# A decoder layer: softmax maxima copied once and repeated by GpSimd, first pass twelve heads ahead, heads paired in the value product

**Profiler page.** The page is one execution under the profiler, slowest core; times in us unless marked ns, Lnnn a source line. Parts: engine busy times, 40 slices in busy tenths (PEclk is TensorE's granted clock), DMA queues, the critical chain, the costliest instruction groups (busy, mean ns, idle before and its releaser), DMA issues.

```text
span 612.7 us, 11794 instructions
## 1 busy us (share of the span) xinstructions
PE 545.3 (89%) x4161; PEld 307.9 (50%) x4161; DVE 450.3 (74%) x1284; ACT 374.4 (61%) x689; POOL 126.8 (21%) x296
## 2 busy tenths in 40 slices
PE   4975888887788899999999999998899999999993
PEld 4753655665565555454544445464444444544441
DVE  3978777675777987887888788756567677776754
ACT  3542777776777888888888888886242342243220
POOL 1543123543434422202022020210100000000000
PEclk9977899998999999999999999999999999999997
DMA  8988868886433205153342509400622522413510
GB/s 186 215 194 169 226 139 180 193 189 188 116 73 63 65 16 136 33 105 73 72 102 42 118 19 155 112 2 23 200 75 85 164 66 91 155 51 111 152 35 17
DMA packets 45228, 67.43 MB, mean 110 GB/s; under 512 B 6450, under 2 KB 32218, under 8 KB 42458
## 3 DMA queue, kind: packets, MB, share of 16 engines
q1 hardware_dynamic: 42898, 62.55, 42.6%
q0 software_dynamic: 1280, 3.67, 2.1%
q10 hardware_dynamic: 992, 0.46, 0.3%
HBM read 55.39 MB, written 11.27 MB: 109 GB/s over the span
## 4 chain that ended last, share of the span: by engine, by line
PE 43%; issue 29%; ACT 14%; DVE 4%; SPq 4%; DMA 3%; POOL 1%; DVEq 0%; POOLq 0%; ACTq 0%
PE banks L773 14%; PE banks L754 9%; ACT q_region L1080 9%; PE banks L737 9%; ACT p_region L1069 3%; PE banks L789 3%; DMA qks_d<-kc_region 2%; ACT o_t L1075 2%; PE banks L799 1%; PE banks L757 1%; SPq L482 1%; PE banks L811 1%; PE banks L783 1%; DVE row_max L1256 1%; SPq L411 1%
## 5 line engine op out<-in xcount | busy, mean ns | idle before, releaser
L1069 ACT ACTIVATE p_region<-banks 128x512 f32<-128x512 f32 (+1 forms) x384 | 195.0, 567 | 42.2 <-PE banks L757 21.8
L1256 DVE TENSOR_REDUCE row_max<-banks 128x1 f32<-128x512 f32 x256 | 160.5, 681 | 32.9 <-PE banks L737 32.9
L1251 DVE CUSTOM_DVE_ANT_0 banks<-banks,mask_qk 128x256 f32<-128x256 f32 (+1 forms) x256 | 84.6, 385 | 33.5 <-PE banks L737 29.9
L1149 ACT ACTIVATE kc_region<-banks 128x512 f32<-128x512 f32 x64 | 38.2, 597 | 105.8 <-PE banks L967 105.8
L754 PE MATMUL banks<-q_region,kc_region 128*128 128x256 bf16 x512 | 96.8, 272 | 6.1 <-ACT p_region L1069 5.8
L737 PE MATMUL banks<-kc_region,q_region 96*128 96x512 bf16 x256 | 97.5, 381 | 0.9 <-DVE row_max L1256 0.9
L1438 DVE TENSOR_TENSOR kc_region<-kc_region,banks 128x512 f32<-128x512 f32 x64 | 43.9, 687 | 42.5 <-PE banks L970 30.2
L1080 ACT CAST q_region<-banks 32x1024 bf16<-32x1024 f32 x64 | 64.3, 1004 | 16.8 <-PE banks L783 15.6
L754 PEld LDWEIGHTS banks<-q_region,kc_region 128*128 128x128 bf16 x512 | 47.7, 98 | 45.1 <-ACT p_region L1069 17.5
L773 PE MATMUL banks<-p_region,v_cross 128*9 128x256 f32 x1024 | 67.1, 380 | 0.0
L954 PE MATMUL banks<-kc_region,ks_region 128*128 128x512 f32 x128 | 65.2, 593 | 0.0
(11 more groups left out here) (152 smaller groups left out, 807.1 us busy)
## 6 DMA issues: line engine op xcount, KB each, us to landing
kc_region<-wt_d SPq DMA_DIRECT2D x128, 128.0 KB, 3.0
kc_region<-kc_d SPq DMA_DIRECT2D x24, 384.0 KB
q_region<-qks_d SPq DMA_DIRECT2D x72, 64.0 KB
ks_region<-qks_d SPq DMA_DIRECT2D x24, 192.0 KB
q_region<-qc_d SPq DMA_DIRECT2D x72, 64.0 KB
qks_d<-kc_region SPq DMA_DIRECT2D x16, 192.0 KB, 5.9
kc_d<-prep_region SPq DMA_DIRECT2D x8, 384.0 KB, 8.0
kc_region<-in_k_plain SPq DMA_DIRECT2D x3, 896.0 KB
```

The source lines that it names most:

```text
L1069: nc.scalar.activation(probs[k.name][:, g % 2, h % G, at:at + size], pass2_bank(x, fill)[:, 0:size], ACT.Exp).then_inc(s.p_ready, 1)
L1149: nc.scalar.activation(silu_g[n % 2], banks[:, n % 2, :], ACT.Silu).then_inc(silu_ready, 1)
L1251: red = nc.vector.tensor_tensor_reduce(out=scores, in0=scores, in1=mask_qk[:].rearrange("p n k -> p (n k)")[:, 0:keys], scale=-1.0, scalar ...
L1256: red = nc.vector.tensor_reduce(row_max[:, j, h:h + 1], pass1_bank(x, fill)[:, at:at + keys], AX_X, ALU.max, negate=True)
```

**Old kernel.**

| what | value |
|---|---|
| median of three runs | 620.79 us |
| the profiled execution, its own time | 614.49 us |
| its span in the trace | 612.7 us |
| PE busy (matmul) | 545.3 us, 89% |
| DVE (VectorE) busy | 450.3 us, 74% |
| ACT (ScalarE) busy | 374.4 us, 61% |
| POOL (GpSimd) busy | 126.8 us, 21% |
| granted TensorE clock, mean | 0.975 |
| chain that ended last: PE, issue, ACT | 43%, 29%, 14% |

**Computes.**

```python
# x (8,256,128), ctx (8,512,128)
q, k, v = split(x @ W_qkv)                       # 16 heads of 8
attn = softmax(q k^T / sqrt(8) - slope[h] * |i - j|, causal)
x = layernorm(x + (attn v) @ W_out)
Q = x @ Wq + bq; K = ctx @ Wk + bk; V = ctx @ Wv + bv
x = layernorm(x + softmax(Q K^T / sqrt(8)) V @ Wo + bo)
scores = softmax(x @ classifier.T)               # 40 experts, top 6 of scores + bias, weights * 2.5
x = layernorm(x + sum_{e<32} w[e] * (silu(x Wg[e]) * (x Wu[e])) Wd[e] + x * sum_{e>=32} w[e])
```

**Modification.** ScalarE copies the turned maxima once, 32 x 256, into one of two small buffers, and GpSimd repeats them over four heads in the query stack. The first pass runs twelve heads ahead instead of eight. The users of the shared bank are placed two steps apart and wait for ScalarE's small copy, not for the repeated one; the query of the cross attention is made one batch later. A head of the first half and its partner of the second half are stored side by side with zeros between, so that a product with 18 value columns adds both into one half of a bank; outputs are copied once a batch and turned in four pieces instead of eight. ScalarE, not GpSimd, applies the norm of the rows, and the stores of rows and queries go to SyncE's queue, which now issues in the order of batches. The weights of the feed-forward part are turned from step 6 of the last batch, its first routing weights at step 13, and the first widened weights go to another buffer and wait for turned raw weights instead of the last exponential. The diff, cut:

```diff
+HALF = H // 2
+VPAIR = 3 * VW
...
-LEAD = 2 * G
+LEAD = 3 * G
+FFN_T = 6
...
-        v_self = sb("v_self", [P, B, NQT, H, VW])
-        v_cross = sb("v_cross", [P, B, NCT, H, VW])
+        v_self = sb("v_self", [P, B, NQT, HALF, VPAIR])
+        v_cross = sb("v_cross", [P, B, NCT, HALF, VPAIR])
...
+            def during(i, fin, far, gone):
+
+                if i == 0:
+                    for b in range(B):
+                        store_kc(b)
+                elif far:
+                    if far.kind.masked or far.b >= NBUF:
+                        load_keys(far)
+                    load_queries(far, range(TERMS))
+                if gone and gone.kind.masked:
+                    store_query(gone)
+                if 2 <= i < 2 + NBUF:
...
+                if 2 <= i < 2 + NBUF:
+                    if i == 2:
+                        sp.wait_ge(kc_stored, 16 * B)
+                        for n in range(PART_BUFS):
+                            sp.wait_ge(qk_stored[n], 16 * N_QK_STORES * len(range(n, B, PART_BUFS)))
+                    early = Batch(CROSS, i - 2)
+                    load_plain(early.n)
+                    load_keys(early)
...
-                        sp.wait_ge(sems["cross"].p_ready, B * CROSS.nb2)
+                        sp.wait_ge(wt_turned, 1 + 2 * NPAIR // 4)
...
+            def repeat_max(x, g):
+
+                k = x.maxima_put(g) - 1
+                pool.wait_ge(max_copied, k + 1)
+                nc.gpsimd.tensor_copy(q_stack[SEL0:P, x.n, G * g:G * g + G],
+                                      max_rows[k % 2][SEL0:P].unsqueeze(1).broadcast_to([SELN, G, S])).then_inc(max_put, 1)
...
+                nc.gpsimd.tensor_tensor(ln_shift[:], ln_shift[:], ln_rstd[:, 0:NQT], ALU.mult).then_inc(s.rstd_ready, 1)
...
+
+            def batch(now, fin, nxt, gone):
                 for t in range(H):
                     x, h = ahead(now, nxt, t)
                     if x and h % G == G - 1:
-                        split_max(x, h // G)
-                    if fin:
-                        if t == 11:
-                            norm_rows(fin)
-                            store_rows(fin)
-                        elif t == 15 and fin.kind.masked:
-                            split_query(fin)
+                        g = h // G
+                        split_max(x, g, x.maxima_put(g) - (1 if g == 2 else 2))
+                    if t == 1 and gone and gone.kind.masked:
+                        split_query(gone)
+                    elif t == 4:
+                        pool.wait_ge(sems[now.kind.name].max_ready, now.b * NG + 4)
+                        repeat_max(now, 2)
+                    elif t == 8:
+                        if nxt:
+                            pool.wait_ge(sems[nxt.kind.name].max_ready, nxt.b * NG + 1)
+                        else:
+                            pool.wait_ge(max_put, now.maxima_put(2))
+                        repeat_max(now, 3)
+                    elif t == 10 and fin:
+                        pool.wait_ge(max_put, now.maxima_put(3))
+                        row_factors(fin)
+                    elif t == 12 and nxt:
+                        pool.wait_ge(sems[nxt.kind.name].max_ready, nxt.b * NG + 2)
+                        repeat_max(nxt, 0)
+                    elif t == 13 and fin and fin.kind.masked:
+                        pool.wait_ge(max_put, nxt.maxima_put(0))
+                        add_bias(fin)
+                    elif t == 14 and nxt:
+                        if fin and fin.kind.masked:
+                            pool.wait_ge(sems["self"].res_ready, fin.b + 1)
+                        else:
+                            pool.wait_ge(max_put, nxt.maxima_put(0))
+                        repeat_max(nxt, 1)
...
+                late, m = g // 2, g % 2
                 if 0 in tiles:
                     if not k.masked and x.first and g == 0:
-                        pe.wait_ge(sems["self"].ot_ready, B * NG)
-                    after(pe, s.ot_ready, b * NG + g)
+                        pe.wait_ge(sems["self"].ot_ready, B)
+                    if g == 0:
+                        after(pe, s.ot_ready, b)
                     pe.wait_ge(s.p_ready, b * k.nb2 + (g + 1) * G * len(k.pairs))
                 for c in tiles:
                     at, kt, qs = k.cols[c]
                     for i in range(G):
-                        mm = nc.tensor.matmul(pv_bank[32 * i:32 * i + VW, 0:qs], values[:, b, kt, G * g + i],
+                        mm = nc.tensor.matmul(pv_bank[32 * i:32 * i + 2 * VW, m * S:m * S + qs],
+                                              values[:, b, kt, G * m + i, VW * late:VW * late + 2 * VW],
                                               probs[k.name][:, g % 2, i, at:at + qs],
-                                              start=(c == 0), stop=(c == k.nkt - 1))
+                                              start=(c == 0 and g == 0), stop=(c == k.nkt - 1 and g == NG - 1))
                 if k.nkt - 1 in tiles:
                     mm.then_inc(s.pv_full, 1)
...
-            def turn_outputs(x, j):
-                for g in range(NG):
-                    mm = nc.tensor.transpose(misc[:, g * P:(g + 1) * P], o_t[:, g, j * P:(j + 1) * P], ident[:])
+            def turn_outputs(x):
+                for j in range(NQT):
+                    for m in range(NG // 2):
+                        mm = nc.tensor.transpose(misc[:, (2 * j + m) * P:(2 * j + m + 1) * P],
...
-            def shared_bank(now, fin, nxt, t):
+            def shared_bank(now, fin, nxt, gone, t):
                 s = sems[fin.kind.name] if fin else None
-                if t == 1:
-
-                    pe.wait_ge(max_put, now.maxima_put(0))
-                    if now.kind.masked:
-                        after(pe, sems["self"].qc_ready, now.b)
+                if t == 0 and gone and gone.kind.masked:
+                    pe.wait_ge(sems["self"].xt_ready, gone.b + 1)
+                    cross_q(gone)
+                elif t == 2:
+                    if gone and gone.kind.masked:
+                        pe.wait_ge(sems["self"].qc_ready, gone.b + 2)
                     else:
-                        pe.wait_ge(sems["self"].qc_ready, B if now.first else B + 1)
-                    turn_max(now, 1)
-                elif t == 3 and fin:
-                    pe.wait_ge(s.ot_ready, fin.b * NG + NG)
-                    pe.wait_ge(max_put, now.maxima_put(1))
-                    turn_outputs(fin, 0)
+                        pe.wait_ge(max_copied, now.maxima_put(1))
+                    turn_max(now, 2)
                 elif t == 4 and fin:
-                    pe.wait_ge(s.att_ready, fin.b * NQT + 1)
-                    turn_outputs(fin, 1)
-                elif t == 5:
+                    pe.wait_ge(s.ot_ready, fin.b + 1)
+                    pe.wait_ge(max_copied, now.maxima_put(2))
+                    turn_outputs(fin)
+                elif t == 6:
                     if fin:
-                        pe.wait_ge(s.att_ready, fin.b * NQT + NQT)
+                        pe.wait_ge(s.att_ready, fin.b + 1)
                     else:
-                        pe.wait_ge(max_put, now.maxima_put(1))
-                    turn_max(now, 2)
-                elif t == 7 and fin:
-                    pe.wait_ge(max_put, now.maxima_put(2))
+                        pe.wait_ge(max_copied, now.maxima_put(2))
+                    turn_max(now, 3)
+                elif t == 8 and fin:
+                    pe.wait_ge(max_copied, now.maxima_put(3))
                     turn_att(fin)
-                elif t == 8 and fin:
+                elif t == 9 and fin:
                     pe.wait_ge(s.att_t_ready, fin.b + 1)
                     output(fin)
-                elif t == 10:
+                elif t == 11 and nxt:
                     if fin:
                         pe.wait_ge(s.y_added, fin.b + 1)
                     else:
-                        pe.wait_ge(max_put, now.maxima_put(2))
-                    turn_max(now, 3)
+                        pe.wait_ge(max_copied, now.maxima_put(3))
+                    turn_max(nxt, 0)
                 elif t == 13 and nxt:
-                    pe.wait_ge(max_put, now.maxima_put(3))
-                    turn_max(nxt, 0)
-                elif t == 14 and fin and fin.kind.masked:
-                    pe.wait_ge(max_put, nxt.maxima_put(0))
+                    pe.wait_ge(max_copied, nxt.maxima_put(0))
+                    turn_max(nxt, 1)
+                elif t == 15 and fin and fin.kind.masked:
+                    pe.wait_ge(max_copied, nxt.maxima_put(1))
                     turn_x(fin)
-                elif t == 15 and fin and fin.kind.masked:
-                    pe.wait_ge(s.xt_ready, fin.b + 1)
-                    cross_q(fin)
...
-                        elif t == 15:
+                        elif t == 13:
                             turn_weights(0)
...
-                nc.scalar.copy(o_t[:, g], pv_bank[:, 0:S]).then_inc(s.ot_ready, 1)
-
```

(135 more changed lines are left out.)

249 lines of the change are left out of this document (134 added, 115 removed).

**Estimate beforehand.** ScalarE's maxima copy was taken to bound the self batches, then GpSimd and TensorE together. Gains of 16 + 8 + 4 less 2.5, about 25 us, off 620.8 gave 595 us, range 581 to 611.

**Effect.** Faster: a run takes 3.3% less time than it did.

The changed kernel took 600.21 us, the median of four runs (596.69 to 601.07), against 620.84 us; the ratio is 0.9666, 95% interval 0.9626 to 0.9706. The forecast was 595 us in a range of 581 to 611. The two profiled executions differ by 14.1 us (612.7 and 598.6 us of span), less than the 20.6 us between the medians, as the profiled execution of the kernel before took 614.49 us, 6.3 us under the median of its kernel.

What follows compares the result with a forecast made beforehand.

Steps and rivals of the forecast that it cites:

- What bounded the self batches: Self batches, 18.17 us each: no engine full; every later user of the shared bank waits for ScalarE's 1.00 us maxima copy.
- What would remain, TensorE: Self batches after the change: TensorE's work, 79% of 18.17 us, remains at 14.3 us a batch.
- What would remain, GpSimd: Self batches: four repeats at 2.4 us each raise GpSimd from 8.1 to about 16 us a batch.
- The self stage as a whole: Eight self batches: some 16.2 us each, set by GpSimd and TensorE together; 2 us less each, 16 us.
- The cross batches: Cross batches, TensorE 96% busy: four fewer output turnings and fewer waits give about 1 us a batch, 8 us in all.
- Ahead of the feed-forward blocks: Before feed-forward: TensorE waits for widened weights, whose load takes 3.16 us; earlier routing saves some 4 us.
- The costs: Preparation and start: an added values copy per preparation batch and four more first-pass heads cost 2 to 3 us.
- The other side: Self batches: GpSimd repeats over 4 us; at 5 us, batches some 26 us, kernel about 665 us; slower chance 0.09.

**Why the forecast held, and where its sum was off.**

The kernel became 3.3% faster (620.8 to 600.2 us) because the four copies per batch that ScalarE made of the maxima shrank from 1.00 to 0.37 us, and because the new schedule, with its first pass twelve heads ahead, lets GpSimd take over the repeating almost without TensorE waiting for it. In a self batch that nothing disturbs, TensorE waited 2.9 us for ScalarE's copy before the change and not at all after it, while the batch fell by 3.1 us. Neither half lowered the time of the kernel alone (the two columns of batches are of undisturbed ones):

| kernel | self batch us | cross batch us | time us |
|---|---|---|---|
| before | 18.16 | 26.26 | 620.8 |
| new schedule, repeat left with ScalarE | 17.03 | 27.36 | 620.8 |
| old schedule, repeat moved to GpSimd | 20.13 | 25.57 | 623.6 |
| both (the change) | 15.05 | 25.55 | 600.2 |
| both, early cross loads spread | 15.03 | 25.55 | 586.3 |
| the same, each repeat made twice | 16.80 | 25.55 | 598.4 |

With the repeat left with ScalarE, the self batches did gain 1.1 us each, but the cross batches lost as much, and one self batch took 26.5 us because TensorE stood still for 7.3 us. TensorE stood there behind loads for the cross attention that are queued early (below), and with these spread out the new schedule alone might have paid; that was not tried. How much of the schedule's part belongs to the lead, to the spacing of the bank's users or to the paired heads was not tried apart, nor why the cross batches grew by 1.1 us.

- **What bounded the self batches.** The prediction said that no engine was full, and that ScalarE's 1.00 us copy stood on the way of every user of the shared bank. That held in the self batches: with this copy put back alone all of the gain was lost, and TensorE waited 1.9 us a self batch for it. In the cross batches the long copy acts another way: behind it the exponentials come late, and TensorE waits for them 1.6 us a batch with the copy put back, 0.8 us before the change and in no listed wait after it.
- **What would remain, TensorE.** It was put at 14.3 us of work in a self batch; 14.03 us were measured.
- **What would remain, GpSimd.** This step failed: a repeat was put at 2.4 us, from rows of operations of another kind (128 columns in 445 ns, 256 in 723 ns, the latter with two inputs), and took 1.04 us. GpSimd's casts, with one input like the repeat, take 192 ns for 8 columns and 398 ns for 256 in the changed kernel; from these two, 1,024 columns come to an estimated 1.04 us. The trace before had the 8 columns only. GpSimd is busy 9.8 us a batch, not 16, and a batch that nothing disturbs takes 15.05 us, not 16.2. With each repeat doubled to 2.1 us, batches took 16.8 us, so the repeat's length does reach the batch, and the size put into it was wrong. The way was another than forecast, though: GpSimd was not full (13.9 of 16.8 us), but came late, and TensorE waited 1.4 us a batch for its repeats. The Trainium skill, "GPSIMD Engine Reference", section "Performance versus the Vector engine", states about 2.6 cycles an element with two inputs and 1.03 for bodies of up to two operations; 1,024 columns at 1.03 cycles of 1.2 GHz would be an estimated 0.88 us. The trace comes near it, with 1.04 us measured for the whole instruction.
- **The self stage as a whole.** Forecast was 2 us less, eight times. Seen was 3.1 us less in an undisturbed batch, but only 10.2 us in all from the first exponential to the attention output of the seventh batch. What the prediction left out is the DMA queue: loads for the cross attention are queued in the third to fifth of eight self batches, though its first pass starts only in the eighth, and they hold up the stacks of the next self batch. TensorE stood still for 6.4 us, its granted clock fell to 0.50 of full (1.2 GHz) and was 0.59 in the mean of the next 5 us, and that batch took 24.8 us. Spreading these loads over later batches gave 13.9 us back. The kernel before issues the same loads (the 896 KB ones at 87, 105 and 123 us) and lost 2.7 us to one self batch of 20.9 us. The new schedule with 17.0 us a batch lost 9.5 us to one batch, so the shorter batches need not be all of the cause; the new order of SyncE's issues may have its part, and the two were not tried apart. Too long a repeat and an overlooked queue had opposite signs, and it is luck that 595 us lay so near.
- **The cross batches.** Forecast was 1 us less each, through fewer turnings and waits; 0.7 us was measured, and 3.4 us in all over the seven stretches between the eighth and the fifteenth finished batch. The cause was named only in part: with the repeat moved alone, and all eight turnings of outputs kept, they already took 25.57 us. It is ScalarE's time that is freed: the waits for its exponentials, 0.8 us a batch, are gone.
- **Ahead of the feed-forward blocks.** Forecast 4 us, measured 2.2 us, and not all of it is a gain: the stretch ahead of it, in which the weights are now turned, takes 27.07 us where the cross batches before it take 25.55. The wait for widened weights is gone, but it was VectorE that had waited 4.5 us for them, and TensorE 1.8 us behind VectorE. TensorE now waits 3.0 us for VectorE's routing, which was pulled ahead, where it had waited 1.9 us.
- **The costs.** 2 to 3 us were charged for the added copies and the longer start; this held: the first exponential came 2.45 us later. (The attention output of the first batch came 2.7 us earlier even so, as it lies in the second self batch and the batches had become shorter.)
- **The other side.** It was said that a repeat of over 4 us would make the kernel slower; it took 1.04 us. The sums of that way do not come out: with 6.4 us of other work, which is 16 less four times 2.4, GpSimd would fill the old batch of 18.17 us at 2.9 us a repeat already, and 8 us more in each of eight batches give about 685 us and not 665.

The store of the query looked like the culprit in the chain of the changed kernel (9% of the span). In the changed kernel TensorE went on at 148.4 us, before GpSimd, which waited for that store until 148.9 us. With that store alone moved to GpSimd's queue the slow batch still took 23.8 us (24.8 before) and the kernel 598.0 us (600.2 before). The Trainium skill, "DMA: Bandwidth & Descriptors", section "Issuing engines are not separate DMA queues", states that transfers share the same 16 engines whichever engine starts them. The trace agrees as to the time: the DMA engines were 82% busy from 105 to 140 us in that run too. The store itself did land sooner, in 12.2 us at most instead of 21.0 us.

**What to carry to other kernels.**

Moving work off an engine that others wait behind pays only if the new owner has time before the work is needed: here the move and the new schedule went together, and neither alone lowered the time. Size a moved operation from rows of its own kind, inputs and types included; two points of another kind missed by a factor of 2.3 here. When a stage gets faster, check what its DMA queue must deliver by the earlier dates, and keep loads that nobody needs yet behind those that the next batch waits for.

**What the runs showed of the hardware.**

GpSimd repeated 32 x 256 over four heads, 32 x 1,024 bfloat16 columns, in 1.04 us, as fast as ScalarE's cast of the same shape from the bank (1.00 us). A full queue shows in SyncE's issues: the three loads of 896 KB took 0.33, 1.56 and 3.69 us to issue in the changed kernel, and 0.33, 1.49 and 0.46 us with the loads spread. After the stop of 6.4 us the same four turnings of outputs took TensorE 1.06 us, where the granted clock was 0.50 of full, against 0.63 us where the granted clock was full.
